# Attention maxima turned as f32, and the output bias added by a product on TensorE

### What does this kernel compute?

```python
def attention(query, key, value, Wq, bq, Wk, bk, Wv, bv, Wo, bo):
    Q = query @ Wq + bq          # K, V likewise; then split into 16 heads
    scores = jnp.einsum('bhqd,bhkd->bhqk', Q, K) / jnp.sqrt(jnp.float32(D_K))
    attn = jax.nn.softmax(scores, axis=-1)
    out = jnp.einsum('bhqk,bhkd->bhqd', attn, V)
    return out.transpose(0, 2, 1, 3).reshape(b, sq, D_MODEL) @ Wo + bo

x = x + jnp.tanh(g_xattn[0]) * attention(layernorm(x), ctx, ctx, ...)
x = x + jnp.tanh(g_ffn[0]) * experts(layernorm(x), ...)   # 8 experts, each takes its top 33 tokens of a batch
```

### What was edited?

The maxima are no longer cut on VectorE ahead of the transpose: TensorE turns them as f32, ScalarE copies the turned rows as bf16 into rows 0 to 15 of `mrow`, and VectorE subtracts that copy from the turned f32 and writes the rest, as bf16, into rows 32 to 47. TensorE turns the maxima two places earlier in its round. The output bias is laid out as a high part in 64 rows and its rest in the other 64 rows of `bo_parts`, and one more matmul with a matrix of 1/64 adds it into the projection; GpSimd's addition to x is gone. VectorE adds the residual after the next `maxima(..., 0)` instead of ahead of `norm_o`.

```diff
+    bo_parts = keep("bo_parts", [P, D], F32R)
+    half_row = keep("half_row", [P, P], F32R)
...
         def stage_b(i):                       (GpSimd)
             for u in range(4):
                 b, r = 4 * i + u, u % 2
-                rows = x2_all[:, bass.ds(b, 1), :].rearrange("p o d -> p (o d)")
-                pool.tensor_tensor(rows, rows, bo_all[:], ALU.add).then_inc(xbo_ready, 1)
...
         def row_max(i, u):                    (ScalarE)
                 act.wait_ge(mt_done, b + 1)
                 need(act, st_done, NG * (b - 1))
-                act.activation(mrow[u % 2][0:MAX_PARTS * NH, :], ps[0:MAX_PARTS * NH, 6, 0:P // 2].bitcast(BF16), ACT.Copy).then_inc(mrow_ready, 1)
+                act.activation(mrow[u % 2][0:NH, :], ps[0:NH, 6, 0:P], ACT.Copy).then_inc(mhi_ready, 1)
...
+        dve.tensor_scalar(half_row[:], ident[:], 0.0, 2.0 / P, ALU.mult, ALU.add)
-        step.then_wait(dve.tensor_tensor(head_sum[:], ident[:, 0:NH], ident[:, NH:2 * NH], ALU.add))
+        step.then_wait(dve.tensor_tensor(head_sum[:], ident[:, 0:NH], ident[:, LOW_AT:LOW_AT + NH], ALU.add))
...
         def maxima(i, u, g):                  (VectorE)
+                if g == 0:
+                    need(dve, mt_done, b - 1)
                 dve.wait_ge(s_done, NG * b + g + 1)
...
-        def cut_first(i, u):
-                dve.wait_ge(max_done, NG * (b + 1))
-                need(dve, mt_done, b)
-                return step.mark(dve.tensor_copy(mparts[:, 0, :], mneg[u % 2][:]))
-        def cut_low(i, u, done):
-                step.wait(done)
-                dve.tensor_tensor(mparts[:, 1, :], mneg[u % 2][:], mparts[:, 0, :], ALU.subtract).then_inc(m_split, 1)
+        def low_max(i, u):
+                dve.wait_ge(mhi_ready, b + 1)
+                dve.tensor_tensor(mrow[u % 2][LOW_AT:LOW_AT + NH, :], ps[0:NH, 6, 0:P], mrow[u % 2][0:NH, :],
+                                  ALU.subtract).then_inc(mrow_ready, 1)
...
         def residual(i, u):
                 dve.wait_ge(proj_done, b + 1)
-                dve.wait_ge(xbo_ready, b + 1)
...
         step.then_wait(dve.tensor_tensor(bo_all[:], ps[:, 7, D:2 * D], bo_all[:], ALU.add))
+        step.then_wait(dve.tensor_copy(bo_parts[:], bo_all[:]))
+        dve.tensor_tensor(bo_parts[P // 2:, :], bo_all[P // 2:, :], f32(bo_parts[P // 2:, :]), ALU.subtract).then_inc(bo_ready, 1)
         dve.wait_ge(gates_ready, 1)
-        dve.tensor_scalar(bo_all[:], bo_all[:], tg[:, 0:1], None, ALU.mult).then_inc(bo_ready, 1)
...
         def step_b(i, u):
             inverse_o(*back, 0)
-            done = cut_first(*ahead)
-            cut_low(*ahead, done)
             summed = sum_o(*back, 0)
-            residual(*out_)
+            low_max(*ahead)
             norm_o(*back, 0, summed)
             maxima(*further, 0)
+            residual(*out_)
             maxima(*further, 1)
...
         def turn_maxima(i, u):                (TensorE)
-                pe.wait_ge(m_split, b + 1)
+                pe.wait_ge(max_done, NG * (b + 1))
-                pe.transpose(ps[0:MAX_PARTS * NH, 6, 0:P // 2].bitcast(BF16), mparts[:].rearrange("p n h -> p (n h)"), ident_b[:]).then_inc(mt_done, 1)
+                pe.transpose(ps[0:NH, 6, 0:P], mneg[u % 2][:], ident[:]).then_inc(mt_done, 1)
...
         def project_o(i, u):
+                pe.matmul(ps[:, 4, 0:D], half_row[:], bo_parts[:], start=True, stop=False)
                 for k in range(KD):
                     ins = product([ps[:, 4, 0:D]], ot_hi[r][:, k, :], ot_lo[r][:, k, :], [w_hi[3][:, k, :]], [w_lo[3][:, k, :]],
-                                  k == 0, k == KD - 1)
+                                  False, k == KD - 1)
...
         def step_b(i, u):
             scores_t(i, u, 2)
+            turn_maxima(*ahead)
             project_o(*out_)
             router_products(*routed)
             scores(*further, 0)
-            turn_maxima(*ahead)
             scores_t(i, u, 3)
```

More of the change, by code:

```diff
@@ L37 @@
 PARTS = 3
-MAX_PARTS = 2
+LOW_AT = 32
 EPS = 1e-5
@@ L263, in build @@
     mneg = [b_(f"mneg{r}", [P, NH], F32) for r in range(2)]
-    mparts = b_("mparts", [P, MAX_PARTS, NH], BF16)
     mrow = [b_(f"mrow{r}", [P, P], BF16) for r in range(2)]
@@ L309, in build @@
     stack_landed = [sem(f"stack_landed{u}") for u in range(4)]
-    s_done, max_done, m_split, mt_done, mrow_ready = (sem(n) for n in ("s_done", "max_done", "m_split", "mt_done", "mrow_ready"))
+    s_done, max_done, mt_done, mhi_ready, mrow_ready = (sem(n) for n in ("s_done", "max_done", "mt_done", "mhi_ready", "mrow_ready"))
     st_done, exp_done, phi_ready, plo_ready = (sem(n) for n in ("st_done", "exp_done", "phi_ready", "plo_ready"))
     pv_done, o_ready, ot_done, othi_ready, otlo_ready = (sem(n) for n in ("pv_done", "o_ready", "ot_done", "othi_ready", "otlo_ready"))
-    proj_done, x2_ready, xbo_ready = sem("proj_done"), sem("x2_ready"), sem("xbo_ready")
+    proj_done, x2_ready = sem("proj_done"), sem("x2_ready")
     router_ready = sem("router_ready")
@@ L544, in _ @@
         low_w(3, wo_lo_ready)
-        pool.wait_ge(bo_ready, 1)
-        pool.wait_ge(xn_ready, NP)
         def stage_b(i):
@@ L1011, in maxima @@
                                   AX, ALU.max, negate=True).then_inc(max_done, 1)
-        def cut_first(i, u):
+        def low_max(i, u):
             b = 4 * i + u
             if within(b, NB):
-                dve.wait_ge(max_done, NG * (b + 1))
-                need(dve, mt_done, b)
-                return step.mark(dve.tensor_copy(mparts[:, 0, :], mneg[u % 2][:]))
-        def cut_low(i, u, done):
-            if within(4 * i + u, NB):
-                step.wait(done)
-                dve.tensor_tensor(mparts[:, 1, :], mneg[u % 2][:], mparts[:, 0, :], ALU.subtract).then_inc(m_split, 1)
+                dve.wait_ge(mhi_ready, b + 1)
+                dve.tensor_tensor(mrow[u % 2][LOW_AT:LOW_AT + NH, :], ps[0:NH, 6, 0:P], mrow[u % 2][0:NH, :],
+                                  ALU.subtract).then_inc(mrow_ready, 1)
         def sums(c):
@@ L1086, in _ @@
             maxima(0, 0, g)
-        cut_low(0, 0, cut_first(0, 0))
-        for g in range(2):
-            maxima(0, 1, g)
+        maxima(0, 1, 0)
+        low_max(0, 0)
+        maxima(0, 1, 1)
         dve.wait_ge(bv_done, 1)
         step.then_wait(dve.tensor_tensor(bo_all[:], ps[:, 7, D:2 * D], bo_all[:], ALU.add))
+        step.then_wait(dve.tensor_copy(bo_parts[:], bo_all[:]))
+        dve.tensor_tensor(bo_parts[P // 2:, :], bo_all[P // 2:, :], f32(bo_parts[P // 2:, :]), ALU.subtract).then_inc(bo_ready, 1)
         dve.wait_ge(gates_ready, 1)
-        dve.tensor_scalar(bo_all[:], bo_all[:], tg[:, 0:1], None, ALU.mult).then_inc(bo_ready, 1)
         dve.wait_ge(const_tr, 1)
@@ L1121, in stage_b @@
                 step_b(i, u)
-        step.rounds(NB // 4, stage_b, 4 * (1 + 2), tail=1)
+        step.rounds(NB // 4, stage_b, 4 * 2, tail=1)
         def ln2_inverse(first, last, n):
@@ L1410, in turn_o @@
                 need(pe, otlo_ready, b)
-                if is_known(b) and b == 0:
-                    pe.wait_ge(bo_ready, 1)
                 for k in range(KD):
@@ L1426, in project_o @@
                     pe.wait_ge(const_ready, 1)
+                    pe.wait_ge(bo_ready, 1)
+                pe.matmul(ps[:, 4, 0:D], half_row[:], bo_parts[:], start=True, stop=False)
                 for k in range(KD):
                     ins = product([ps[:, 4, 0:D]], ot_hi[r][:, k, :], ot_lo[r][:, k, :], [w_hi[3][:, k, :]], [w_lo[3][:, k, :]],
-                                  k == 0, k == KD - 1)
+                                  False, k == KD - 1)
                 ins.then_inc(proj_done, 1)
```

### What did one profiled run look like?

The page is one execution under the profiler, slowest core; times in us unless marked ns, Lnnn a source line. Parts: engine busy times, 40 slices in busy tenths (PEclk is TensorE's granted clock), DMA queues, the critical chain, the costliest instruction groups (busy, mean ns, idle before and its releaser), DMA issues.

```text
span 437.7 us, 11195 instructions
## 1 busy us (share of the span) xinstructions
PE 379.9 (87%) x3771; PEld 365.6 (84%) x3771; DVE 320.9 (73%) x693; ACT 266.6 (61%) x493; POOL 187.5 (43%) x173
## 2 busy tenths in 40 slices
PE   2899975888787887728699999999999999999895
PEld 2799954778787777717699999999999999999795
DVE  6789874799999999779592847657392938474584
ACT  4589966677787778587753535445353535352595
POOL 2256667587787878328404040311304040400144
PEclk9999988799999999656899999999999999999999
DMA  7466799365646662000204032322305041200022
GB/s 218 158 195 192 196 224 313 99 176 164 178 135 169 181 221 74 24 13 1 97 1 153 40 97 96 96 96 90 101 17 175 0 147 45 96 1 0 13 85 97
DMA packets 39626, 48.95 MB, mean 112 GB/s; under 512 B 3534, under 2 KB 33452, under 8 KB 39596
## 3 DMA queue, kind: packets, MB, share of 16 engines
q1 hardware_dynamic: 37964, 46.99, 35.5%
q10 hardware_dynamic: 1632, 1.57, 1.2%
HBM read 34.79 MB, written 8.39 MB: 99 GB/s over the span
## 4 chain that ended last, share of the span: by engine, by line
PE 59%; DVE 19%; issue 7%; ACT 5%; SPq 4%; DMA 3%; POOL 1%; DVEq 1%; ACTq 0%; POOLq 0%
PE ps L1283 16%; PE ps L1287 16%; PE ps L1285 16%; DVE mneg L1010 3%; DVE mparts L1019 3%; DVE mparts L1025 2%; SPq L343 2%; PE ps L1363 2%; PE ps L1595 2%; DMA vring<-vparts 2%; PE ps L1610 2%; SPq L418 1%; PE ps L1382 1%; DVE o L1048 1%; ACT yrow_hi L880 1%
## 5 line engine op out<-in xcount | busy, mean ns | idle before, releaser
L583 POOL TENSOR_TENSOR w_lo<-w1raw,w_hi 128x2048 fp32r<-128x2048 f32 x7 | 32.2, 4603 | 132.8 <-ACT w_hi L798 132.8
L556 POOL TENSOR_TENSOR p_lo<-p,p_hi 128x512 f16<-128x512 f32 x64 | 73.6, 1159 | 24.8 <-ACT p_hi L731 23.9
L846 ACT ACTIVATE h<-ps,const_t 128x528 f32<-128x528 f32 x64 | 44.9, 701 | 42.4 <-PE ps L1287 42.4
L1255 DVE TENSOR_SCALAR xsel<-ps,const_t 128x528 f32 (+1 forms) x16 | 12.3, 768 | 59.6 <-PE ps L1287 59.6
L1283 PE MATMUL ps<-xs_hi,w_hi 128*128 128x264 f32 x256 | 52.1, 285 | 3.4 <-DVE xs_lo L1210 3.4
L1283 PE MATMUL ps<-h_hi,w_hi 128*128 128x264 f32 x256 | 52.8, 287 | 0.0
L1285 PE MATMUL ps<-xs_lo,w_hi 128*128 128x264 f32 x256 | 52.5, 287 | 0.0
L1287 PE MATMUL ps<-xs_hi,w_lo 128*128 128x264 f32 x256 | 52.5, 286 | 0.0
L1285 PE MATMUL ps<-h_lo,w_hi 128*128 128x264 f32 x256 | 52.1, 285 | 0.0
L1287 PE MATMUL ps<-h_hi,w_lo 128*128 128x264 f32 x256 | 52.1, 285 | 0.0
L1244 DVE TENSOR_TENSOR h_lo<-h,h_hi 128x528 fp32r<-128x528 f32 x64 | 45.4, 709 | 2.2
(11 more groups left out here) (195 smaller groups left out, 1090.8 us busy)
## 6 DMA issues: line engine op xcount, KB each, us to landing
w1raw<-in_L_ffn_w_dram SPq DMA_DIRECT2D x8, 1024.0 KB, 4.8
w2raw<-in_L_ffn_w_dram SPq DMA_DIRECT2D x8, 1024.0 KB, 5.5
vring<-vparts SPq DMA_DIRECT2D x8, 400.0 KB, 3.6
qk_scratch<-qparts SPq DMA_DIRECT2D x16, 192.0 KB, 2.5
qk_scratch<-kparts SPq DMA_DIRECT2D x16, 192.0 KB, 2.9
qst<-qk_scratch SPq DMA_DIRECT2D x16, 192.0 KB, 2.8
kst<-qk_scratch SPq DMA_DIRECT2D x16, 192.0 KB, 3.3
qst<-qk_scratch SPq DMA_DIRECT2D x16, 128.0 KB, 2.9
```

The lines of the kernel that those rows point to most:

```text
L556: pool.tensor_tensor(p_lo[r][:, heads, :], p32[:, g], p_hi[r][:, heads, :], ALU.subtract).then_inc(plo_ready, 1)
L583: pool.tensor_tensor(w1_lo[:], w1raw[:], f32(w1_hi[:]), ALU.subtract).then_inc(w1lo_ready, 1)
L846: act.activation(h32[m % 2][:], ps[:, 2 * (m % 2):2 * (m % 2) + 2, 0:HALF], ACT.Gelu, bias=b1_col(e, m)).then_inc(gelu_done, 1)
```

### How long did it take before?

| what | value |
|---|---|
| time, median of 3 runs | 441.32 us (438.7 to 442.18) |
| profiled execution, its own time | 439.44 us |
| span of the profiled execution | 437.7 us |
| busy share: PE, DVE, ACT, POOL | 87%, 73%, 61%, 43% |
| mean granted TensorE clock | 0.944 |
| HBM traffic over the span | 99 GB/s |

### What was predicted before the run?

VectorE was taken to bound the 16 attention rounds; without the cast and subtraction a round falls from 6.77 to 5.75 us, 1.0 us less, 16 us in all: 441.3 - 16 = 425.5 us, range 418 to 433 us (8 in 10).

### What happened to the run time?

New time over old: 0.9744, so faster.

The kernel after takes 428.64 us (median of 4 runs, 425.73 to 429.38) beside 440.8 us of the kernel before in the same comparison: 12.2 us less, a ratio of 0.9744 with a 95% interval from 0.9703 to 0.9786. The profiled execution took 428.34 us, with a span of 426.6 us and a mean granted clock of 0.962.

The account below looks back on a forecast made before the run.

Parts of the forecast that it names:

- the cast and the subtraction of the maxima: VectorE, attention rounds: 0.96 and 1.11 us on 16 elements a partition, 2.07 us a round saved, all on the path.
- The new subtraction: VectorE, attention rounds: one subtraction of 128 elements out of PSUM, put at 0.3 us from 0.42 us for 256 elements.
- The bias product: TensorE, attention rounds: one added matmul, at most 0.28 us, less when pipelined, on top of 5.6 us a round.
- GpSimd's addition of 0.78 us a round: GpSimd, attention rounds: the addition drops out of 5.4 us a round and was off the path.
- the new round: Attention stage: 5.75 us a round expected instead of 6.77 us, 1.0 us less, near TensorE's and ScalarE's own work.
- every wait for the maxima: Attention stage: TensorE idles 11.4 us ahead of the maxima's transpose, ScalarE 11.9 us ahead of copying it, from 103 to 175 us.
- the way to end slower: Attention rounds: subtraction takes 1.11 us, VectorE idles for ScalarE's copy, residual delays TensorE; 0.35 us more a round, 447 us; slower 0.02.

### Why was the prediction right, and which term was mis-sized?

The forecast was 425.5 us with a range from 418 to 433; measured were 428.64 us. The forecast gain was 16 us, the measured one 12.2 us. A round below is one step of the attention stage; there is one for each of the 16 batches.

**The main cause: two small VectorE operations that stood behind GpSimd.** The prediction said that VectorE bounds the attention rounds, and that the cast and the subtraction of the maxima, 2.07 us a round, lie on the path. That held. With only the part on the maxima changed the kernel took 429.0 us; with only the bias moved it took 438.8 us beside 439.4 us of the kernel before. The prediction gave no reason for 2 us on 16 elements a partition. The cast takes 0.13 us and the subtraction 0.18 us where GpSimd is idle, and 0.96 and 1.11 us where it runs, when both end 0.02 to 0.04 us after an instruction of GpSimd. So some 1.8 of the 2.07 us were waiting, which the profile counts as busy time of VectorE. Cutting the same maxima at the same place with three reductions, which took 0.17 to 0.19 us beside a busy GpSimd, brought the kernel before to 426.5 us, with the bias still on GpSimd. The new subtraction has one operand in PSUM (TensorE's result memory) and one in SBUF, and took 0.28 us in every round, beside a busy GpSimd too. So the change helps because its one new operation does not wait; turning the maxima as f32 is a way to get there, and not needed for the gain. What the earlier place of the transpose and the later residual add was not tried alone. By the Trainium skill, "SBUF — State Buffer", section "Who interferes with whom", VectorE and GpSimd share a pair of SBUF ports, which the instruction that issues first holds to its end; a VectorE cast contends for it when it runs in a two-port mode, a VectorE instruction with two SBUF inputs contends with a GpSimd instruction that reads SBUF, and a reduction on this chip never does. The traces agree, with 0.96 us for the cast, 1.11 us for the subtraction and 0.17 us for a reduction beside a busy GpSimd; in which mode the cast ran no run shows.

**The new subtraction**, put at 0.3 us from the time of another one out of PSUM: 0.28 us.

**The bias product**, put at 0.28 us or less and counted in TensorE's new work: 0.36 us from start to end, but the next matmul starts 0.19 to 0.20 us after it starts. It costs nothing that is seen: with and without the whole bias part the rounds take 6.21 and 6.26 us. GpSimd's addition of 0.78 us a round was off the path, as forecast.

**The mis-sized term: the new round, 5.75 us forecast, 6.2 us measured.** The prediction added up each engine's own work and took away every wait for the maxima. The work came out near the forecast: by the busy times from 103 to 163 us of the kernel after, in rounds of 6.21 us, VectorE has 5.1 us a round (5.0 forecast), TensorE 5.8 us (5.6 and the bias product), ScalarE 5.2 us (5.7). TensorE is the nearest bound, as forecast; the assumption that it would be reached was wrong. VectorE now waits 1.0 us a round for ScalarE's copy of the maxima, TensorE 0.3 us a round for VectorE's last maximum ahead of the transpose. The prediction had seen the first of these waits, as the way to end slower, and left it out of the sum. Undoing it takes more than one step, since each engine works its list in order. With ScalarE's copy of the maxima one place earlier the wait halved, but VectorE's normalisation behind it then met GpSimd and took 0.89 instead of 0.40 us: 6.20 us a round. With the normalisation moved ahead of the subtraction as well that wait was gone, and VectorE waited 0.6 us for scores that TensorE makes behind the transpose: 6.09 us. With those scores ahead of the transpose too the round is 5.82 us, TensorE 96% busy, and the kernel takes 425.3 us. So the forecast round was near what the work allows; the order in which the change puts it costs the 0.4 us. The reductions in the kernel before, without any of these moves, reach 5.88 us.

**The sum.** In the profile the rounds gave 8.65 us, not 16: 0.6 us a round instead of 1.0. The prediction put nothing on what lies outside them. Behind them 3.9 us were gained, against 1.45 us lost at the start. These 2.5 us make the forecast time look better than the forecast round was, and that is luck. Of the 3.9 us, 2.1 lie between the last copy of the maxima and the last residual. TensorE's granted clock averaged 0.77 in this stretch before and 1.00 after. These parts rest on one profile each; whether the change brings the higher clock about was not tried, and the cause of the rest, which is no larger than the scatter between profiles, stays open.

### What carries over to other kernels?

A tiny VectorE operation that takes a microsecond may be waiting inside its own busy time, as the two here did: look what GpSimd runs beside it, compare with the same instruction where GpSimd is idle, and put it in a form that doesn't wait (here one operand out of PSUM, 0.28 us, or a reduction, 0.17 to 0.19 us). When such a bound is taken away, the sum of each engine's work is only a floor of the new round; every new hand-over between engines that work in order (here copy, then subtract) has to be placed so that its result is there when the next engine comes to it. Removing one such wait often shows the next, so the orders are worth changing together.

### What did the runs show of the hardware that was not expected?

VectorE's waits for GpSimd hit other instructions when the timing shifts. The normalisation, a product of two SBUF operands, takes 0.27 us in a round of the kernel before where it falls into a gap of GpSimd (at 133.74 us), but 0.58 us on average from 103 to 155 us in the run with the reductions, where it had become the one that meets GpSimd, and 0.89 us in the run with the earlier copy.

The clock at the end of the stage goes with some 2.5 us of the whole. From about the last copy of the maxima to the last residual, in four profiles (kernel before; kernel after; the normalisation moved ahead of the subtraction; the copy one place earlier):

```profile
167.50:186.00 18.50, 15.17 (x176) 13.84 (x174) 14.68 (x53) 13.31 (x29) 10.29 (x11) 0.77 0.08 29
...
160.30:176.60 16.30, 12.74 (x185) 11.49 (x183) 14.45 (x53) 13.31 (x30) 9.98 (x11) 1.00 0.11 34
...
157.00:175.90 18.90, 16.12 (x185) 14.99 (x183) 14.67 (x52) 13.35 (x30) 10.51 (x11) 0.76 0.09 30
...
155.00:174.50 19.50, 16.41 (x190) 15.28 (x188) 15.03 (x52) 14.08 (x31) 11.07 (x12) 0.78 0.09 29
```

The second and the third hold the same 185 matmuls. With a granted clock of 1.00 (2.4 GHz) TensorE is busy 12.7 us and the stretch takes 16.3 us; with 0.76, a mixture of that level and 1.2 GHz, it is busy 16.1 us and the stretch takes 18.9 us. From the last copy to the last residual, exactly taken, the stretch is 15.8 to 15.9 us in the two profiles with a clock of 1.00, 16.5 to 17.1 us in the three with 0.90, and 17.6 to 19.1 us in the five with 0.76 to 0.80; in three of the ten the copy itself comes one place earlier, which makes the stretch a little longer. What TensorE did before does not tell them apart: from 103 to 155 us its clock was 1.00 in all ten, and it was busy 93% of that stretch in the kernel after (1.00 at the end), 94% with the normalisation moved (0.76), 83% in the kernel before (0.77) and 96% with all three moves (0.90). Between the profiles of the kernel after and of the run with the normalisation moved, the rounds gave 1.6 us and this stretch took 2.5 us, so that the shorter rounds did not show in the profiled time.
